# Stacking query and key rows with selector matmuls instead of through DRAM

### Which function is being tuned?

```python
x = layernorm(x + self_attention(x))         # 16 heads of 16; causal, ALiBi bias, biases bq bk bv bo
x = layernorm(x + cross_attention(x, ctx))   # 32 heads of 8; axial RoPE on q and k; bias bout
x = layernorm(x + ffn(x))                    # silu(x Wg) * (x Wu), 1024 wide, then Wd
# scores = q k^T / sqrt(d);  probs = softmax(scores);  out = (probs v) Wo + b
```

### Which lines change?

Each of four quads i (32 channels of each 128-channel chunk) is stacked by two matmuls of a 0/1 matrix against the high and the low parts, which add up in one PSUM bank of 96 rows; ScalarE or VectorE copies the bank to float16 into the same place to which the loads went. The DRAM scratch goes. The matrices are made on VectorE from the identity. With it: 14 matmuls on zeros open TensorE's program; the softmax scale of the self queries moves from the weights (a ScalarE pass) into the head mask of `spread_q`; the value bias is added by a matmul of a row of ones; ScalarE instead of VectorE places the self values; angles come first on VectorE from an input of their own; constant rows are loaded from ScalarE's queue; the gate weights are loaded and split before self attention's maxima are done, and the second half of the down weights has a buffer of its own; the cross key projections move from ahead of self attention into it. Core of the diff:

```diff
     def _(sp):
-        load_late(0)
-        sp.dma_start(K3[C][:, :, 0:TOK], a["ctx_T"]...)
-        move_rows(S, 0, 0)
-        move_rows(S, 0, 1)
-        load_rows(S, 0, 0)
-        load_rows(S, 0, 1)
+        sp.dma_start(bv_row, a["bv_row"]).then_inc(s_bv, 16)
+        for t in range(NT):
+            sp.dma_start(ctx_raw[t], ...)
+        load_late(0)
         store_angles()
-        move_rows(S, 1, 0)
-        move_rows(S, 1, 1)
+        load_ffn("wg")
         load_angles()
-        load_rows(S, 1, 0)
-        load_rows(S, 1, 1)
-        shift_row(S, 0)
         sp.dma_start(stream[:]..., a["x_tok"]...)
+        shift_row(S, 0)
+        sp.dma_start(biases[:], a["biases"]).then_inc(s_const, 16)
         load_late(1)
-        move_rows(C, 0, 1)
+        load_ffn("wu")
         shift_row(S, 1)
-        load_ffn("wg")
-        load_rows(C, 0, 1)
-        move_rows(C, 1, 1)
-        load_ffn("wu")
-        load_rows(C, 1, 1)
         for i in range(2):
             load_ffn_down(i)
-        for t in range(NT):
-            move_rows(C, t, 0)
-            load_rows(C, t, 0)
         shift_row(C, 0)
...
     def _(act):
+        def rows(L, t, o, i):
+            act.wait_ge(L.sel[o], QUADS * t + i + 1)
+            if L is C and not o:
+                wait_spread(act, S, t)
+            nc.scalar.activation(row_home(L, t, o, i), row_bank(L, t, o, i)[0:STACK, :],
+                                 ACT.Copy).then_inc(L.rows[o][0], 1)
-        act.wait_ge(s_w["wq"], 16)
-        nc.scalar.activation(s_raw["wq"], s_raw["wq"], ACT.Copy, scale=S.d ** -0.5).then_inc(s_wq_scaled, 1)
...
     def _(dve):
+        def rows(L, t, o, i):
+            dve.wait_ge(L.sel[o], QUADS * t + i + 1)
+            nc.vector.tensor_copy(row_home(L, t, o, i), row_bank(L, t, o, i)[0:STACK, :]).then_inc(L.rows[o][1], 1)
...
     def _(pe):
+        def select_rows(L, t, o, quads=range(QUADS)):
+            for i in quads:
+                ...
+                to = row_bank(L, t, o, i)[0:STACK, :]
+                for half in range(2):
+                    last = nc.tensor.matmul(to, sel[:, o, half, i], part16[o][t][:, half].rearrange("p c n -> p (c n)"),
+                                            start=half == 0, stop=half == 1)
+                last.then_inc(L.sel[o], 1)
...
-        pe.wait_ge(s_wq_scaled, 1)
+        pe.wait_ge(s_zeros, 1)
+        for _ in range(NWARM):
+            nc.tensor.matmul(psO[1][:], zeros[:, 0:P], zeros, start=True, stop=True)
         pe.wait_ge(s_x[0], 16)
+        pe.wait_ge(s_w["wq"], 16)
         project_raw(0, 0)
         pe.wait_ge(s_w["wk"], 16)
         project_raw(0, 1)
+        pe.wait_ge(s_sel, 5)
+        select_rows(S, 0, 0)
+        select_rows(S, 0, 1)
         pe.wait_ge(s_x[1], 16)
         project_raw(1, 0)
-        project_raw(1, 1)
-        pe.wait_ge(s_w["wv"], 16)
-        project_v_raw(0)
-        project_v_raw(1)
-        cw.wait(pe, "wk")
-        for t in range(NT):
-            pe.wait_ge(s_clo, t + 1)
-            project(C, t, 1)
         pe.wait_ge(s_mask, 3)
         for m in range(S.STEPS):
             max_scores(S, 0, m)
         transpose_maxima(S, 0)
+        project_raw(1, 1)
+        project_v_raw(0)
+        select_rows(S, 1, 0)
         scores(S, 0, 0)
+        scores(S, 0, 1)
+        select_rows(S, 1, 1)
+        attend(S, 0, 0)
+        project_v_raw(1)
...
+        project(0, 1)
+        project_out(S, 0, 1)
+        project(1, 1)
         scores(S, 1, 0)
...
+        project(0, 0)
         transpose_attn(S, 1, 1)
+        select_rows(C, 0, 1)
         project_out(S, 1, 1)
+        select_rows(C, 1, 1)
+        project_v(0)
+        project_v(1)
+        select_rows(C, 0, 0)
         transpose_input(S, C.xtr, 1)
+        project(1, 0)
         for m in range(C.STEPS):
             max_scores(C, 0, m)
         transpose_maxima(C, 0)
+        select_rows(C, 1, 0)
         for k in range(C.STEPS):
             scores(C, 0, k)
...
```

More of the change, by code:

```diff
@@ L54, with __init__ @@
 class Weights:
[L57 to L65, removed]
+    def __init__(self, nc, ctx, name, raw, loaded, hi={}, lo={}):
+        self.nc, self.raw, self.loaded = nc, raw, loaded
+        self.hi, self.lo = ({n: given[n] if n in given else ctx.enter_context(
+            nc.sbuf_tensor(f"{name}_{n}_{half}", list(w.shape), F32R))[:] for n, w in raw.items()}
+            for half, given in (("hi", hi), ("lo", lo)))
         self.pieces = {n: [slice(k, k + step) for step in (min(w.shape[1], max(1, 1024 // w.shape[2])),)
@@ L128, in __init__ @@
         self.vb = sem("v_placed")
-        self.scr = [[sem(f"{n}_parts_stored{t}") for t in range(NT)] for n in "qk"]
-        self.qr = [sem(f"q_rows_loaded{t}") for t in range(NT)]
-        self.kr = [sem(f"k_rows_loaded{t}") for t in range(NT)]
+        self.sel = [sem(f"{n}_rows_selected") for n in "qk"]
+        self.rows = [[sem(f"{n}_rows_by_{e}") for e in ("act", "dve")] for n in "qk"]
         self.const_rows = sem("const_rows_loaded")
@@ L162, in spreads, with rows_of @@
         return (range(self.G - 3), range(max(0, self.G - 3), self.G))[who]
+    def rows_of(self, t, o, who):
+        if o and (t == 0 or self.rope):
+            return (range(QUADS), range(0))[who]
+        return range(who, QUADS, 2)
 def decoder_layer(nc, a, out):
@@ L207, in build @@
     mask_q, mask_k = (sb(n, [P, 512], BF16) for n in ("mask_q", "mask_k"))
-    biases = sb("biases", [P, 3, E], F32)
-    bv_bc, s_bo, x_bo = (biases[:, i] for i in range(3))
+    biases = sb("biases", [P, 2, E], F32)
+    s_bo, x_bo = (biases[:, i] for i in range(2))
+    bv_row, ones_row = On[0:1, 0].rearrange("p b n -> p (b n)"), On[0:1, 1, 0]
     angle = sb("angles", [P, 4, ANGLES], F32)
     pack = sb("small_inputs", [P, sum(PACK.values())], F32)
[L214 to L217, removed]
+    rope_pack = sb("rope_inputs", [P, sum(ROPE.values())], F32)
+    part = {}
+    for buf, widths in ((pack, PACK), (rope_pack, ROPE)):
+        at = 0
+        for n, width in widths.items():
+            part[n] = buf[:, at:at + width]
+            at += width
+    zeros = PT[1][:, 512:768].bitcast(BF16)
+    first_act = sb("first_act", [P, 2], F32)
+    sel = sb("row_selectors", [P, 2, 2, QUADS, STACK], F16)
     bqk = part["bqk"].rearrange("p (o c) -> p o c", o=2)
@@ L312, in build, with row_bank, row_home, wait_row @@
     i_chunk = [slice(SEQ * b, SEQ * (b + 1)) for b in range(BPT)]
-    scratch = {L: a[f"{n}_scratch"] for L, n in ((S, "s"), (C, "x"))}
     x_out = out.rearrange("(t r p) e -> t p r e", r=NP, p=P)
     table = a["table"]
+    def row_bank(L, t, o, i):
+        if L is C and o or L is S and t:
+            return psM[i % 2]
+        if L is S:
+            return (psX[0], psX[1], psM[1], psO[0])[i]
+        return psO[i % 2] if t else (psX + psO)[i]
+    def row_home(L, t, o, i):
+        return (k3(L, t)[0:STACK, 2 * i:2 * i + 2] if o else Qr[t][:, 2 * i:2 * i + 2]).rearrange("r g n -> r (g n)")
+    def wait_row(eng, L, t, o, i):
+        who = 0 if i in L.rows_of(t, o, 0) else 1
+        n = sum(len(L.rows_of(u, o, who)) for u in range(t)) + list(L.rows_of(t, o, who)).index(i) + 1
+        eng.wait_ge(L.rows[o][who], n)
+    def wait_rows(eng, L, t, o):
+        for who in range(2):
+            n = sum(len(L.rows_of(u, o, who)) for u in range(t + 1))
+            if n:
+                eng.wait_ge(L.rows[o][who], n)
     def wait_spread(eng, L, t):
@@ L341, in _ @@
     def _(sp):
[L342 to L363, removed]
         def shift_row(L, t):
@@ L561, in high @@
             act.wait_ge(S.qkproj[o], t + 1)
-            bank = (psJ, psM)[o][t]
+            bank = proj_bank(t, o)
             for ch in range(EC):
@@ L654, in _ @@
         nc.scalar.activation(angle[:, 2], angle[:, 2], ACT.Sin).then_inc(s_sines, 1)
-        plain(0)
-        cw.split_high(act, "wv")
-        sw.split_high(act, "wo")
-        plain(1)
-        rot_high(0)
+        nc.scalar.activation(first_act[:, 1:2], minus_half[:], ACT.Exp).then_inc(s_first, 1)
+        act.wait_ge(s_pack, 16)
+        high(0, 0)
+        high(0, 1)
+        rows(S, 0, 0, 0)
+        rows(S, 0, 0, 2)
+        for i in range(QUADS):
+            rows(S, 0, 1, i)
+        high(1, 0)
+        cw.split_high(act, "wk")
+        sw.split_high(act, "wo")
+        cw.split_high(act, "wv")
+        for p in range(2):
+            fw.split_high(act, "wg", p)
+        high(1, 1)
+        place_v_self(0)
+        rows(S, 1, 0, 0)
         probs(S, 0, 0)
+        rows(S, 1, 0, 2)
         probs(S, 0, 1)
+        rows(S, 1, 1, 0)
+        rows(S, 1, 1, 2)
+        place_v_self(1)
         probs(S, 0, 2)
@@ L670, in _ @@
         attn_high(S, 0, 1)
-        fw.split_high(act, "wg", 0)
-        fw.split_high(act, "wg", 1)
+        plain(0)
+        probs(S, 1, 0)
+        probs(S, 1, 1)
+        plain(1)
+        rot_high(0)
         probs(S, 1, 2)
         probs(S, 1, 3)
+        input_high(C.xtr, C.xhi, 0)
         attn_high(S, 1, 0)
```

(123 more changed lines are left out.)

256 lines of the change are left out of this document (135 added, 121 removed).

### What does the profiler show before the change?

How to read it: one execution, slowest core, us unless ns; L and a number is a source line. 1 busy time by engine, 2 the same in 40 slices (tenths; PEclk the granted TensorE clock), 3 DMA queues, 4 the chain that set the end, 5 groups by cost and what they waited for, 6 DMA issues and landing times.

```text
span 171.7 us, 3572 instructions; the slowest of 8 cores (167.1 to 171.7 us)
## 1 busy us (share of the span) xinstructions
PE 112.0 (65%) x1188; PEld 96.5 (56%) x1188; DVE 90.5 (53%) x191; ACT 54.7 (32%) x90; POOL 51.5 (30%) x61
## 2 busy tenths in 40 slices
PE   0069983302987694805344049958899999999960
PEld 0058872201655483704243037847689999999950
DVE  0002687617677677476499045364445753456453
ACT  0132630002523656411453071234551434032400
POOL 5604230019900195440207800001010435126302
PEclk9999999555599998555555555599999999999997
DMA  4991254748113959102302400000000000000101
GB/s 80 240 290 44 83 157 109 215 122 297 41 34 97 338 207 286 61 2 61 92 0 63 97 0 4 0 4 4 4 2 6 0 0 0 4 0 31 34 0 63
DMA packets 8834, 13.61 MB, mean 79 GB/s; under 512 B 1300, under 2 KB 7060, under 8 KB 8804
## 3 DMA queue, kind: packets, MB, share of 16 engines
q1 hardware_dynamic: 8592, 12.82, 25.0%
q0 software_dynamic: 224, 0.56, 1.6%
HBM read 10.67 MB, written 2.65 MB: 78 GB/s over the span
## 4 chain that ended last, share of the span: by engine, by line
PE 42%; DMA 28%; issue 9%; DVE 9%; SPq 4%; ACT 3%; POOL 2%; DVEq 1%; POOLq 0%; ACTq 0%
DMA s_split_parts<-k 7%; PE pv L1146 5%; DMA q<-maxima_t 4%; DMA q<-in_f_wg 4%; DMA x_split_parts<-q 4%; DMA q_rows<-x_split_parts 4%; DMA probs<-in_s_wq 4%; PE max_scores L1100 4%; PE chain L1031 3%; PE chain L1033 3%; PE chain L1032 3%; PE scores L1128 2%; PE max_scores L1031 2%; PE max_scores L1033 2%; PE scores L1032 2%
## 5 line engine op out<-in xcount | busy, mean ns | idle before, releaser
L490 POOL TENSOR_TENSOR rstd<-rstd,minus_half 128x1 f32<-128x1 f32 x12 | 6.7, 557 | 59.0 <-DVE rstd L832 59.0
L602 ACT ACTIVATE probs<-scores 128x512 f32<-128x512 f32 x24 | 14.1, 597 | 17.3 <-PE scores L1128 16.9
L1146 PE MATMUL pv<-values,probs 128*64 128x64 f32 x384 | 18.0, 244 | 1.3 <-ACT probs L602 1.1
L1146 PEld LDWEIGHTS pv<-values,probs 128*64 128x64 f32 x384 | 15.7, 156 | 3.4 <-issue 2.9
L777 DVE TENSOR_REDUCE maxima<-max_scores 128x8 f32<-128x512 f32 x18 | 11.8, 686 | 6.8 <-PE max_scores L1100 6.7
L496 POOL TENSOR_TENSOR self_w_then_hidden<-s_k,self_w_then_hidden 128x512 fp32r<-128x512 f32 x7 | 9.0, 1290 | 13.1 <-ACT self_w_then_hidden L641 13.1
L1039 PE MATMUL chain<-q,probs 128*128 128x256 f32 x16 | 5.6, 515 | 10.2 <-ACT probs L645 10.2
L473 POOL TENSOR_TENSOR rot<-rot,cos_sin 128x512 f32<-128x512 f32 x4 | 5.6, 1394 | 20.7 <-DMA cos_sin<-cos_sin_table 12.2
L1128 PE MATMUL scores<-q,x_k 97*64 97x256 f16 x64 | 7.7, 329 | 5.0 <-DMA q<-maxima_t 5.0
L769 DVE TENSOR_SCALAR q<-q_rows,small_inputs 96x2048 f16<-96x2048 f16 x10 | 7.6, 806 | 5.6 <-DMA q_rows<-x_split_parts 4.8
L1100 PE MATMUL max_scores<-x_k,q 96*128 96x64 f16 x96 | 6.3, 240 | 6.4 <-DVE q L769 6.4
(11 more groups left out here) (168 smaller groups left out, 357.3 us busy)
## 6 DMA issues: line engine op xcount, KB each, us to landing
probs<-in_late_w SPq DMA_DIRECT2D x2, 512.0 KB, 8.2
q<-in_f_wg SPq DMA_DIRECT2D x1, 1024.0 KB, 7.4
q<-in_f_wu SPq DMA_DIRECT2D x1, 1024.0 KB, 10.0
probs<-in_f_wd SPq DMA_DIRECT2D x2, 512.0 KB, 4.8
q<-in_x_T SPq DMA_DIRECT2D x2, 256.0 KB, 5.3
s_split_parts<-q SPq DMA_DIRECT2D x4, 128.0 KB
s_split_parts<-k SPq DMA_DIRECT2D x4, 128.0 KB
q_rows<-s_split_parts SPq DMA_DIRECT2D x2, 256.0 KB, 3.7
```

The costliest lines, as they stand in the source:

```text
L602: nc.scalar.activation(PT[pr][:, bass.ts(x, 512)], psX[k % 2][:], ACT.Exp).then_inc(L.exp, 1)
L1146: last = nc.tensor.matmul(psO[pr][(h % 2) * SEQ:(h % 2 + 1) * SEQ, col:col + VW], PT[pr][:, bass.ts(h, SEQ)], vb(L, t)[:, pr, h * L.VS:h * ...
```

### How long did it take before?

| | before |
|---|---|
| time, median of 2 runs | 175.86 us (172.3 and 179.41) |
| profiled execution, its own time | 173.3 us |
| its span, slowest core (all: 167.1 to 171.7) | 171.7 us |
| busy PE / DVE / ACT / POOL | 112.0 / 90.5 / 54.7 / 51.5 us |
| chain that ended last | PE 42%, DMA 28%, issue 9%, DVE 9% |
| mask matmul, bfloat16, 128x512 (L1123) | 440 ns |
| exponential of one PSUM bank, 128x512 (L602) | 597 ns |
| high-part cast of the projected rows of one tile, 128x512 to float16 (L581) | 0.63 us |

### Did it help?

New time over old: 1.029, so slower.

The changed kernel is slower: against the kernel before the ratio is 1.029, 95% interval 1.024 to 1.035 (about 176.5 us against 171.5). The profiled execution took 176.84 us, its span is 175.0 (before: 173.3 and 171.7).

A forecast was written before the change was run, and what follows sets the result against it. The prediction took the kernel, where the change acts, as bound by waits for rows travelling through DRAM, not by an engine. Its terms summed to minus 25 from a 171.7 us span, 147, so 148 executed; 138 to 158 in 8 of 10 cases.

The forecast's parts named there:

- The first tile's rows, minus 12: First tile of self attention: selections instead of the DRAM round trip save 12 us of the 23 from 18.88 to 41.97.
- the opening, minus 2: Start of the kernel: no ScalarE pass over the query weights, and TensorE enters warm, saving 2 us.
- Work that had filled idle time, plus 6: Self attention: projections and selections that filled idle time, and 32 copies, now fall there and cost 6 us.
- The gate weights, minus 6: Gate weights arrive early, so their 7.37 us leave the chain; the normalisation behind still needs its inputs: 6 us saved.
- The cross trips, minus 9: Cross attention: two trips of about 7.6 and 8.7 us shrink to some 3.5 each, saving 9 us.
- The clock, minus 2: Between 78 and 112 us, a busier TensorE may hold the full clock, saving 2 us.
- The strongest way to the other side: From 42 to 100 us, ordered ScalarE and VectorE copies and splits become the chain, half clock stays; time stays 174 us.

### Why was the prediction wrong?

The prediction was 148 us from a sum of six terms, faster with chance 0.95. The kernel became slower by 2.9%. The main cause of that outcome is the order of the engines' programs: ahead of the last normalisation of self attention, VectorE now waits for ScalarE's copies of cross keys, splits weights and copies rows. That normalisation starts 4.6 us later (78.5 against 73.9 us) and the last matmul ends 4.1 us later; the same work in another order, in one execution, ends 3.4 us earlier. The sum of the prediction had no term for passes placed ahead of that normalisation. Between the two the loss does not stay the same: it shrinks to 1.1 us at the first cross maxima matmuls and grows again by 2.1 up to the transpose of their maxima, where VectorE makes four passes of rotation between the maxima instead of two. Why the removed waits had brought nothing to set against it, term by term:

- **The first tile's rows, minus 12, and the opening, minus 2.** The mechanism was right and the size too large: the first scores came 8.4 us earlier. Copies and selections were as cheap as estimated (four quads in about 2 us of TensorE). But from the transpose of the maxima to the scores it takes 8.4 us, no less than before (7.8), now filled with projections and selections instead of a queue of transfers. The 23 us from which the term was taken are also those of the core whose first scores come last (41.97 us, median 38.1). The matmuls on zeros account for 1.4 us: without them the first maxima start at 19.3 instead of 17.8.
- **Work that had filled idle time, plus 6.** Right in kind, and the step that failed by size: 12.6 us between the first scores of tile 0 and of tile 1 became 21.0, the whole lead. Core by core TensorE is busy 17.8 us there instead of 9.7: waits for DRAM had been sheltering its projections. With the value projection of the second tile and the cross key projections left out (about 5.8 us, three matmuls of 1.4 us in their place) the changed kernel's end came 4.3 us earlier, so they are half of this. The other half, by the traces selections of the second tile (2.3 us) and the output projection of the first (2.1), was not taken out in a run.
- **The gate weights, minus 6.** This step failed. The wait of 7.37 us left the chain, and the first input transposes started 6 us earlier (57.2 against 63.2 us), but they only moved ahead of other work in TensorE's order: the last transpose of self attention starts at 64.3 us before and 65.2 after, and the query projection of the first tile now stands in front of it. A wait in the chain was priced by its length. How much of it other work would have taken anyway was not isolated.
- **The cross trips, minus 9.** This step failed too. Both were long, but little of them was exposed. Before, TensorE idled 5.0 us for the first query trip, beside which its projection of the second tile had run; the changed kernel idles there 2.7 us for ScalarE's value placing, and from the second input transposes to the first cross maxima 11.0 us became 8.2, a gain of 2.7. The second trip ran beside the maxima and the DMA that sends them into the query operand (`shift_row`), which stayed (4.9 us from transposed maxima to first cross scores before, 4.5 after). The key trip was hidden: with the keys alone put back through DRAM in the changed kernel its end came 1.6 us earlier, and in the reordered kernel 1.6 us later, at a lower granted clock.
- **The clock, minus 2.** The mean granted clock rose (0.816 to 0.882 on the profiled core), but not where the term had it: from 90 to 110 us it is 0.50 to 0.51 in both kernels. It gave 2.0 us earlier, in the scores, maxima and attention matmuls between the first scores of the two tiles (9.1 to 7.1 us; granted clock from 30 to 50 us on the profiled cores 0.50 and 0.65 before, 1.00 and 0.92 after), and the added work took them.
- **The strongest way to the other side.** It was named: copies and splits on ScalarE and VectorE, in strict order, become the new chain from 42 to 100 us, and the time stays at 174. That is close to what happened in cross attention, at 2.5 us less than measured; up to the first scores of tile 1 it was TensorE's own work and not the copies that took the lead. The chance of 0.05 for not faster was the error of judgement: three of the six terms had priced a wait by most of its length.

The copies cost more by where they stand than by their amount. A copy of 96x512 float32 from PSUM took VectorE 0.68 us, and a spread of 96x2048 float16 in SBUF 0.74. The Trainium skill, "VectorE: DVE Perf Modes", section "Why PSUM operands drop a tier", says that any float32 operand in PSUM keeps VectorE at its basic rate; the trace agrees, as the copy moves a quarter of the elements in nearly the same time. Dear as they are for their size, all 32 copies stay when the order is mended, and the last matmul then ends 0.6 us behind the kernel before.

With the order mended and those projections left out, the kernel was faster than before (ratio 0.983, interval 0.977 to 0.988), though it then does less work than it must. The two causes are thus separate and largely add. What stays open: which engine's move in the new order brings how much, what the other half of the added TensorE work costs when taken out, and whether another order could keep the lead.

### What carries over to other kernels?

A transfer in the chain is worth what the next path beside it leaves exposed, not its length; before removing it, list what each engine does meanwhile, for that work will need a new place. Where engines run fixed programs, follow one item that everything waits for (here the last sum before a normalisation) and let no pass stand before it that something later needs, above all none that waits for another engine.

### What did the runs show of the hardware?

Less TensorE work went with a lower granted clock: with the cross keys' matmuls taken out of the reordered kernel it was 0.50 to 0.79 over the eight cores from 70 to 76 us instead of 1.00, and the next eight selection matmuls took 3.3 to 3.6 us instead of 1.9. That pair was run on two chips; with the keys taken out of the changed kernel, on the chip of the reordered one, it was 0.50 to 0.92. A fuller TensorE can pay for a part of its work.

VectorE's normalising pass of 128x256 float32 took 0.40 us at 79.50 us in the changed kernel, and 1.37 at 69.94, where GpSimd was in a product of two SBUF operands from 69.64 on, until 71.17. VectorE's row:

```profile
69.94 1.37 DVE L890 TENSOR_SCALAR stream<-stream,mean_var,rstd 128x256 f32<-128x256 f32 x1
```

GpSimd's rows of the same kernel:

```profile
69.64 1.53 POOL L483 TENSOR_TENSOR rot<-rot,cos_sin 128x512 f32<-128x512 f32 x1 [0.27 <-POOL values L468]
76.26 1.40 POOL L500 TENSOR_TENSOR rstd<-rstd,minus_half 128x1 f32<-128x1 f32 x1 [5.09 <-DVE rstd L875]
```

The reverse at 76.26: GpSimd's power of one column took 1.40 us beside VectorE's weight split, and 0.56 at 51.42. The Trainium skill, "SBUF — State Buffer", section "Terms", has the two engines share a port pair that one of them holds for a whole instruction; both pairs of times agree with it.
